# Row stacks of a 16-head attention written by DMAs inside SBUF instead of by selection matmuls, with three stack buffers and another choice of PSUM banks

## What was changed

- The stacks of a batch are written by 16 DMAs of SyncE's queue (`stack`), each from 64 partitions of `split` (one parity of the heads, one part, q or k) to 8 partitions of a stack (8 heads, 256 columns each, 64 KB). The columns of wq and wk are permuted on the host (`by_parity`), so that the 64 rows of a parity are neighbours. The selection matrices, `make_stacks` and the copies out of PSUM are gone.
- There are three stack buffers. The rows that stay (zeros, mask) are made once and copied to buffers 1 and 2 by eight DMAs (`copy_pads`); batch 3 uses buffer 0 again.
- `h2hi` and `h2lo` share the memory of `split`, `u` and `h2T` that of `early`. The stacks use 80 rows instead of 96.
- PSUM banks: each use takes, of the banks allowed to its kind, the one that has been unused longest, and banks 6 and 7 join those for turned rows and projections.
- The expert pairs begun up to slot 94, instead of up to slot 75, use the tanh form of the gate (one ScalarE table for all of them).
- Some steps move in the lists; s4, h1, f3, s5, p4 and k1 now come ahead of slot 0. GpSimd's work takes its place from the same list. Expert loads 2 to 4 are issued after the stacks of batches 0 to 2, the rest after those of batch 3.

```diff
 
-NSTACK = 2
+NSTACK = 3
 M_STEPS = [("mT0", 8, 8), ("mT1", 16, 16)]
 C_STEPS = [("uT0", 30, 30), ("uT1", 31, 31), ("cT", 33, 33), ("wo", 35, 35), ("square", 36, 36), ("h2", 37, 37),
            ("h2T", 40, 40), ("router", 42, 42)]
 ROUTE_STEPS = [("route_exp1", 42, 42), ("route_top", 44, 44), ("route_exp2", 44, 44), ("route_weights", 45, 45)]
-FIRST_STEPS = """f0 g0 xn0 f1 q0 g1 s0 xn1 s1 p0 q1 o0 p1 s2 o1 f2 s3 n0 p2 g2 h0 o2 xn2 p3 k0
-                 e0 q2 e1 o3 e2 w0 e3 n1""".split()
-MIXED_STEPS = {0: "s4 h1", 1: "f3", 2: "k1 s5", 3: "p4 g3", 4: "e4 xn3", 5: "o4 p5", 6: "e5 q3", 7: "o5 s6", 8: "e6 n2",
-               9: "p6 s7", 10: "e7 h2", 11: "o6", 12: "p7 k2", 13: "w1", 14: "o7", 16: "n3", 17: "e8", 19: "h3",
-               21: "e9 k3", 25: "e10", 29: "e11", 31: "w2", 33: "e12", 37: "e13", 41: "e14", 45: "e15", 47: "w3"}
+FIRST_STEPS = """f0 g0 xn0 f1 z0 q0 g1 s0 xn1 s1 p0 f2 q1 o0 p1 s2 g2 o1 s3 n0 p2 xn2 h0 o2 k0 p3 t0
+                 q2 o3 s4 n1 w0 f3 s5 h1 p4 k1""".split()
+MIXED_STEPS = {0: "g3 o4", 1: "p5 xn3", 2: "o5", 3: "q3 n2", 4: "s6", 5: "s7", 6: "h2", 7: "p6 w1", 8: "k2 o6 m0", 9: "p7",
+               10: "o7", 11: "n3 m1", 13: "h3", 15: "k3 m2 m3", 18: "m4", 27: "c3", 31: "w2", 42: "m5 m6 m7 m8", 47: "w3"}
+BANKS = {"turn": (0, 1, 6), "proj": (2, 3, 7), "sum": (4, 5), "misc": (4, 5)}
 EARLY_AT = {47: 1, 62: 1}
...
-def bank_uses(pairs):
-
-    place = {}
-    for banks, uses in pairs:
-        for n, use in enumerate(uses):
-            place[use] = (banks[n % len(banks)], n // len(banks))
+def bank_uses(kinds, uses):
+
+    place, taken, count = {}, {}, {}
+    for n, (kind, use) in enumerate(uses):
+        bank = min(kinds[kind], key=lambda i: taken.get(i, i - 8))
+        place[use] = (bank, count.get(bank, 0))
+        taken[bank], count[bank] = n, count.get(bank, 0) + 1
     return place
 
 
...
     NG = NH // 2
-    NSEL = 96
...
+    last_exp = SLOTS_A
 
...
-            pair_uses["misc"].append(("o", i))
+            uses.append(("turn", ("o", i)))
...
-        if stage == "e":
-            pair_uses["proj"] += [("stq", i), ("stk", i)]
+            uses.append(("proj", ("v2", i)))
...
-    place = bank_uses([((0, 1), pair_uses["turn"]), ((2, 3), pair_uses["proj"]),
-                       ((4, 5), pair_uses["sum"]), ((6, 7), pair_uses["misc"])])
+            uses.append(("sum", ("down", i)))
+    place = bank_uses(BANKS, uses)
...
-        sel_q, sel_k = sb("sel_q", [P, 2, NG, NSEL], F32R), sb("sel_k", [P, 2, NG, 64], F32R)
-        h2hi, h2lo = sb("h2hi", [D, NB * L], F32R), sb("h2lo", [D, NB * L], F32R)
+        h2hl = split[:].rearrange("p n h q s -> p (n h q s)").rearrange("p (h s) -> p h s", h=2)
+        h2hi, h2lo = h2hl[:, 0], h2hl[:, 1]
...
-        u = sb("u", [P, NQ, L])
+        u = early[:, 2 * NB * LK:2 * NB * LK + NQ * L].rearrange("p (g s) -> p g s", g=NQ)
...
         xn_ready, hs_ready, hi_ready = sem("xn_ready"), sem("hs_ready"), sem("hi_ready")
         nb_ready = sem("nb_ready")
...
+
+        def stack(eng, b, heads):
+
+
+            s = b % NSTACK
+            eng.wait_ge(hi_ready, b + 1)
+            is_read(eng, ("qk2", b))
+            if b >= NSTACK:
+                is_full(eng, ("exp", NH * (b - NSTACK + 1) - 1))
+            for p in heads:
+                for a in range(2):
+                    for c in range(2):
+                        r = 32 * p + 16 * a + 8 * c
+                        for qk, part, stack in ((0, a, q_st[r:r + 8, s]), (1, c, k_st[r:r + 8, s, p * NG:(p + 1) * NG])):
+                            rows = split[64 * p:64 * p + 64, b % 2, part, qk, :].bitcast(F32)
+                            eng.dma_start(stack.bitcast(F32), rows).then_inc(stacked[b], 16)
+
+        def copy_pads(sp, s):
+            words, maxima = k_st[:].bitcast(F32), q_st[:].bitcast(F32)
+            sp.dma_start(words[0:32, s, NG:], words[0:32, 0, NG:]).then_inc(padded[s], 16)
+            sp.dma_start(words[32:64, s, :NG], words[32:64, 0, :NG]).then_inc(padded[s], 16)
+            sp.dma_start(words[64:NSEL, s], words[64:NSEL, 0]).then_inc(padded[s], 16)
+            sp.dma_start(maxima[64:NSEL, s], maxima[64:NSEL, 0]).then_inc(padded[s], 16)
 
...
+                load_expert(sp, e)
+            sp.wait_ge(picks_ready, 2)
+            sp.wait_ge(pads_ready, 1)
+            for b in range(1, NSTACK):
+                copy_pads(sp, b)
+            stack(sp, 0, (0, 1))
+            for b in range(1, NSTACK):
+                stack(sp, b, (0, 1))
+            for e in range(NRAW, 5):
+                load_expert(sp, e)
+            stack(sp, NSTACK, (0, 1))
+            for e in range(5, NEXP):
                 load_expert(sp, e)
             for b in range(NB):
                 is_read(sp, ("down", max(n for n, it in enumerate(dense) if it[1] == b)))
...
-            step(nc.gpsimd.memset(sel_q[:].rearrange("p a g m -> p (a g m)").bitcast(F32), 0.0))
-            step(nc.gpsimd.memset(sel_k[:].rearrange("p a g m -> p (a g m)").bitcast(F32), 0.0))
...
-            def select_rows(part):
-
-                heads = ident[:].rearrange("p (g i d) -> p g i d", i=2, d=DH)
-                for i in range(2):
-                    one = heads[:, :, i].unsqueeze(2).broadcast_to([P, NG, 2, DH])
-                    rows_q = sel_q[:, part, :, 32 * i:32 * i + 32].rearrange("p g (a c d) -> p g a c d", a=2, c=2)
-                    nc.gpsimd.tensor_copy(rows_q[:, :, part], one).then_inc(sel_ready, 1)
-                    rows_k = sel_k[:, part, :, 32 * i:32 * i + 32].rearrange("p g (a c d) -> p g a c d", a=2, c=2)
-                    nc.gpsimd.tensor_copy(rows_k[:, :, :, part], one).then_inc(sel_ready, 1)
-
             def clear_pads(s):
                 words = k_st[:, s].bitcast(F32)
                 step(nc.gpsimd.memset(words[0:32, NG:], 0.0))
-                nc.gpsimd.memset(words[32:64, :NG], 0.0).then_inc(pads_ready, 1)
+                step(nc.gpsimd.memset(words[32:64, :NG], 0.0))
+                nc.gpsimd.memset(q_st[64:NSEL, s].bitcast(F32), 0.0).then_inc(pads_ready, 1)
                 pool.wait_ge(pads_ready, s + 1)
+
+            def clear_maxima(b):
+                is_full(pool, ("exp", NH * (b - NSTACK + 1) - 1))
+                pool.wait_ge(w_split, 5)
+                nc.gpsimd.memset(q_st[64:NSEL, b % NSTACK].bitcast(F32), 0.0).then_inc(pads_ready, 1)
+                pool.wait_ge(pads_ready, b - NSTACK + 2)
+
 
...
                 is_read(pool, ("h2T", b))
+                if b == 0:
+                    pool.wait_ge(stacked[2], 256)
+                    pool.wait_ge(stacked[3], 256)
...
-                split_weights(e)
-            for b in range(2, NB):
-                norm3(b)
...
+                        step(nc.gpsimd.tensor_scalar(bv_row, bv_row, tg[:, 0:1], None, ALU.mult))
+                    add_bias(i)
+                elif stage == "o" and i % TB == TB - 1:
+                    norm2(i // TB)
+                elif stage == "z":
+                    pool.wait_ge(norm1_out, 2)
+                    pool.wait_ge(xb_ready, 1)
+                    clear_pads(i)
+                elif stage == "t":
+                    tables()
+                elif stage == "m":
+                    split_weights(i)
+                elif stage == "c":
+                    clear_maxima(i)
+                elif stage == "a":
+                    for kind, b in read_at.get(i, []):
+                        if kind == "square":
+                            norm3(b)
+                        if kind == "h2T":
+                            split_h2(b)
 
 
         @block.scalar
...
-                    is_full(act, ("stk", 4 * (b - 2) + 3))
+                    act.wait_ge(stacked[b - 2], 256)
                 nc.scalar.copy(split[:, b % 2, 0].rearrange("p q s -> p (q s)"),
...
-            def stacks_out(i):
-                b, part = i // 4, i % 4
-                s, gs = b % NSTACK, 2 * part
-                if b >= NSTACK:
-                    is_full(act, ("exp", NH * (b - NSTACK) + 4 * part + 3))
-                if i == 0:
-                    act.wait_ge(pads_ready, 1)
-                if i == 4:
-                    act.wait_ge(pads_ready, 2)
-                if b > 0:
-                    is_full(act, ("stq", i))
-                    nc.scalar.copy(q_st[0:NSEL, s, gs:gs + 2, :].rearrange("p g s -> p (g s)"),
-                                   b_of(("stq", i))[0:NSEL]).then_inc(free(("stq", i)), 1)
-                is_full(act, ("stk", i))
-                for p in range(2):
-                    last = nc.scalar.copy(k_st[32 * p:32 * p + 32, s, p * NG + gs:p * NG + gs + 2, :].rearrange("p g s -> p (g s)"),
-                                          b_of(("stk", i))[32 * p:32 * p + 32])
-                    if p == 0:
-                        last.then_inc(k_half, 1)
...
                     use = ("mT", b, half)
                     is_full(act, use)
-                    rows = b_of(use)[64:NSEL, 0:L].unsqueeze(1).broadcast_to([32, NG // 2, L])
```

(125 more changed lines are left out.)

1 line of the change is left out of this document (removed).

## What the kernel has to compute

```python
x = x + jnp.tanh(g_xattn[0]) * _L0_xattn_ref(_layernorm(x), ctx_768, Wq, bq, Wk, bk, Wv, bv)
x = x + jnp.tanh(g_ffn[0]) * _L0_ffn_ref(_layernorm(x), norm1_w, norm2_w, wq, wk, wv, wo, router_w, ...)

def _L0_xattn_ref(image_features, text_features, Wq, bq, Wk, bk, Wv, bv):
    query = jnp.einsum('bqi,ih->bqh', image_features, Wq) + bq
    key = jnp.einsum('bkt,th->bkh', text_features, Wk) + bk
    value = jnp.einsum('bkt,th->bkh', text_features, Wv) + bv
    weights = jax.nn.softmax(jnp.einsum('bqh,bkh->bqk', query, key) * scale, axis=-1)
    return jnp.einsum('bqk,bkh->bqh', weights, value)

def _L0_ffn_ref(X, ...):                       # D_MODEL 128, N_HEADS 16, D_HEAD 8, N_EXPERTS 8, TOP_K 2, D_FF 256
    h = rmsnorm(X, norm1_w)
    q, k, v = ((h @ w).reshape(B, S, N_HEADS, D_HEAD) for w in (wq, wk, wv))
    attn = jax.nn.softmax(jnp.einsum('bshd,bthd->bhst', q, k) * D_HEAD ** -0.5, axis=-1)
    X = X + jnp.einsum('bhst,bthd->bshd', attn, v).reshape(B, S, d) @ wo
    h2 = rmsnorm(X, norm2_w).reshape(B * S, d)
    topw, topi = jax.lax.top_k(jax.nn.softmax(h2 @ router_w, axis=-1), TOP_K)
    combine = jnp.sum(jax.nn.one_hot(topi, N_EXPERTS) * jax.nn.softmax(topw, axis=-1)[..., None], axis=1)
    shared = swiglu(h2, sh_gate, sh_up, sh_down)
    eout = jnp.einsum('etf,efd->etd', jax.nn.silu(h2 @ e_gate) * (h2 @ e_up), e_down)   # every expert, every token
    return X + (shared + jnp.einsum('etd,te->td', eout, combine)).reshape(B, S, d)
```

## Where the time went without the edit

| | |
|---|---|
| median of 3 runs | 265.34 us (265.28 to 267.71) |
| the profiled execution's own time | 265.57 us |
| its span, first to last instruction | 263.8 us |
| mean granted TensorE clock | 0.941 of full speed |
| TensorE matmuls busy | 220.2 us (83%) |
| VectorE busy | 155.4 us (59%) |
| ScalarE busy | 134.0 us (51%) |
| GpSimd busy | 50.6 us (19%) |
| DMA traffic | 6.32 MB, the transfers issued by SyncE's queue 8.3% of 16 engines |

### Profiler output for the unedited kernel

The page is one execution under the profiler, slowest core; times in us unless marked ns, Lnnn a source line. Parts: engine busy times, 40 slices in busy tenths (PEclk is TensorE's granted clock), DMA queues, the critical chain, the costliest instruction groups (busy, mean ns, idle before and its releaser), DMA issues.

```text
span 263.8 us, 4600 instructions
## 1 busy us (share of the span) xinstructions
PE 220.2 (83%) x1671; PEld 187.5 (71%) x1671; DVE 155.4 (59%) x397; ACT 134.0 (51%) x249; POOL 50.6 (19%) x81
## 2 busy tenths in 40 slices
PE   7791677787867788799979859999999959999995
PEld 6461556465756556577676639888899949999995
DVE  2658515880776935357438796663556565555554
ACT  2942364415286678698868744555424732222220
POOL 6609301154210700001810530011002000000000
PEclk9998668986799999999999998999999989999999
DMA  5900000002020210000330000000000000000000
GB/s 135 278 3 0 1 2 0 0 0 65 0 60 0 66 56 1 2 0 2 82 98 2 0 2 0 0 2 4 1 22 0 0 2 20 2 1 21 1 2 20
DMA packets 5174, 6.32 MB, mean 24 GB/s; under 512 B 448, under 2 KB 3392, under 8 KB 5152
## 3 DMA queue, kind: packets, MB, share of 16 engines
q1 hardware_dynamic: 5152, 6.02, 8.3%
HBM read 5.50 MB, written 0.52 MB: 23 GB/s over the span
## 4 chain that ended last, share of the span: by engine, by line
PE 58%; ACT 16%; DVE 15%; issue 6%; POOL 4%; DVEq 0%; ACTq 0%; POOLq 0%
PE bank L1051 11%; PE bank L1040 6%; PE bank L1039 6%; PE bank L1041 6%; PE bank L1022 5%; PE bank L1007 4%; ACT k_st L501 4%; PE bank L930 3%; PE bank L996 3%; DVE mxs L782 3%; ACT k_st L438 2%; ACT ep L548 2%; PE bank L1060 2%; PE bank L867 2%; PE bank L891 2%
## 5 line engine op out<-in xcount | busy, mean ns | idle before, releaser
L782 DVE TENSOR_REDUCE mxs<-bank 128x2 f32<-128x512 f32 x64 | 43.1, 689 | 20.4 <-PE bank L996 19.6
L548 ACT ACTIVATE ep<-bank 128x512 f32<-128x512 f32 x64 | 37.6, 599 | 19.3 <-PE bank L1007 18.2
L1039 PE MATMUL bank<-h2hi,whi 128*128 128x256 f32 x144 | 44.0, 306 | 0.0
L1051 PE MATMUL bank<-down_s,early 128*128 128x128 f32 x288 | 39.3, 280 | 3.4 <-DVE early L802 3.3
L1040 PE MATMUL bank<-h2lo,whi 128*128 128x256 f32 x144 | 41.4, 288 | 0.0
L1041 PE MATMUL bank<-h2hi,wlo 128*128 128x256 f32 x144 | 41.0, 285 | 0.0
L1051 PEld LDWEIGHTS bank<-down_s,early 128*128 128x128 f32 x288 | 36.1, 196 | 4.0 <-DVE early L802 4.0
L996 PE MATMUL bank<-k_st,q_st 96*128 96x256 f32 x128 | 30.8, 322 | 6.5 <-DVE mxs L782 3.8
L568 ACT ACTIVATE early<-bank 128x512 f32<-128x512 f32 x28 | 16.6, 597 | 38.2 <-PE bank L1041 38.2
L802 DVE TENSOR_TENSOR early<-early,bank 128x512 f32<-128x512 f32 x28 | 19.2, 687 | 27.9 <-PE bank L1041 21.4
L1007 PE MATMUL bank<-q_st,k_st 96*128 96x256 f32 x128 | 28.5, 304 | 2.7 <-ACT k_st L501 1.2
(11 more groups left out here) (146 smaller groups left out, 341.9 us busy)
## 6 DMA issues: line engine op xcount, KB each, us to landing
raw<-expert_w SPq DMA_DIRECT2D x9, 256.0 KB, 2.8
down_s<-expert_w SPq DMA_DIRECT2D x9, 128.0 KB, 2.7
early<-ctx_T SPq DMA_DIRECT2D x1, 672.0 KB, 9.3
xs<-x_tiles SPq DMA_DIRECT2D x2, 256.0 KB, 5.1
out_dram<-x SPq DMA_DIRECT2D x4, 128.0 KB, 2.0
ffn_s<-ffn_w SPq DMA_DIRECT2D x1, 261.0 KB, 9.3
attn_s<-attn_w SPq DMA_DIRECT2D x1, 242.0 KB, 2.8
early<-ctx_T SPq DMA_DIRECT2D x1, 224.0 KB, 6.4
```

The costliest lines, as they stand in the source:

```text
L548: nc.scalar.activation(ep[:, n % NEP].rearrange("p t s -> p (t s)"), b_of(("exp", n))[:], ACT.Exp, scale=SCALE_H).then_inc(free(("exp", n) ...
L782: nc.vector.tensor_reduce(mxs[:, half % 2, :, 64 + h:65 + h], b_of(("max", n))[:].rearrange("p (t s) -> p t s", t=TB), AX_X, ALU.max).then ...
L1039: pe.matmul(bank, whi[:, fs], h2hi[:, hs], start=True, stop=False)
L1051: last = pe.matmul(b_of(("down", n))[:, j * D:(j + 1) * D], act_t[:, n % 2, f * L + j * P:f * L + (j + 1) * P], down_s[:, f, e * D:(e + 1) ...
```

## A guess before measuring

The prediction took TensorE's instruction stream to bound the kernel from the first head slot on. It summed 50 us ahead of slot 0, 115 and 84 to 249 us of span, 250 us of time, range 241 to 260.

## On the chip

Run time went down by 7.9%.

The kernel after takes 245.51 us (median of 4 runs, 245.03 to 245.65) against 266.52 us for the kernel before in the same session: ratio 0.9206, 95% interval 0.9141 to 0.9271. That is 21 us less, where 15 were forecast; the time lies in the forecast range.

What follows compares the result with a forecast made beforehand.

Steps and rivals of the forecast that it cites:

- Bound by TensorE's instruction stream: From the first head slot (about 46 us) on: TensorE sets the pace, busy 112.1 of 134 us, then 77 of 84.
- The removal of the selection matmuls: Head slots, three batches: 16.4 us of TensorE work go, from 17.8 us less one step of batch 0.
- on which scores and selection matmuls waited only now and then: Head slots: 14.9 us of ScalarE's copies go too; TensorE's scores and selection matmuls were said to wait on them only occasionally.
- The stage from slot 0 to the point 84 us ahead of the end: Head slots onward: 92.7 us of TensorE work plus 22 us idle, about 115 us instead of 134.
- the idle time, which the forecast held fixed: TensorE's idle time from slot 0 to the last 84 us: kept at 22 us.
- A loss ahead of slot 0: Before slot 0: issuing 16 DMAs takes 7 to 15 us, then landing; slot 0 starts near 50 us instead of 46.45.
- The rival for a slower kernel: Head slots: eight-partition writes take 35 us or more per batch, every batch waits, about 275 us; slower by over 1%: 0.08.
- The last 84 us the change leaves alone: Last 84 us, nearly all expert pairs: unchanged, apart from a few ScalarE table loads that the tanh form avoids.

## Review

### Why the prediction was right in its time and only in part in its reason

The main cause of the gain: the work of building the stacks left two engines at once, and the larger part of it was not TensorE's selection matmuls but ScalarE's copies out of PSUM. The copies stood in order with the exponentials, 21.9 us of them in the 90.2 us between slot 0 and the first expert pair. On the chain of work that ended last in the old kernel they had 11.8 us of that stage, the selection matmuls 6.4.

With stand-ins for both kinds of work put back, the new kernel took 258.8 us, so 13.3 of the 21 us came back. With the matmuls alone it took 253.9 (8.4 more), with the copies alone 259.0 (13.5 more). In the old kernel the same was seen from the other side, for two of the four batches: cutting the copies to almost nothing saved 6.6 us (260.5 us, ratio 0.9752 to the old kernel), cutting three quarters of the matmuls' columns 3.0 (264.1 us, 0.9887), and both 8.5 (258.7 us, 0.9682).

In one point the two sides differ. In the old kernel the gains nearly add; in the new one the matmuls cost 8.4 us alone and nothing beside the copies. The granted clock was not the same in these runs: between slot 0 and the first expert pair it was 0.75 on average with the copies alone and 0.87 with both, against 0.89 with neither. So this does not show that the matmuls were free in the old kernel, where that clock was 0.94.

Step by step:

- "Bound by TensorE's instruction stream" in the head slots: this step held only in part. It took a busy share of 84% for a bound. The removal of the selection matmuls was counted in full, 16.4 us. Put back alone into the new kernel, 96 lighter matmuls kept TensorE busy 11.2 us more and cost 8.4 us of time (253.9 us). Cut alone from the old one they went partly into idle time, which grew from 17.0 to 19.3 us. That the time came out right all the same is luck in part: the matmuls' removal gave less than counted, and the copies' removal, for which nothing was counted, made up for it.
- ScalarE's copies, "on which scores and selection matmuls waited only now and then": this was the wrong reading, and the main one. It also counted only one of the two lines of copies, 14.9 of 21.9 us. TensorE's rows name a copy as releaser for few microseconds, but the chain of work that ended last has 11.8 us of copies in this stage, more than of any other work (TensorE's scores have 11.2). Cutting 24 copies in the old kernel saved 6.6 us.
- What the copies cost in the new kernel is another matter. 36 copies put back alone brought it to 259.0 us, 13.5 more. In the profiled execution the stage grew by 13.9 us, and 11.3 of these are the same 418 matmuls running slower: 67.0 us busy instead of 55.7, at a mean granted clock of 0.75 instead of 0.89. TensorE, with waits of 1.5 and 1.9 us for ScalarE, ran only 2.0 to 2.5 of 4 us in most stretches ahead of the fall, then the clock was 1.2 GHz for 20 us. In the old kernel the clock was 1.00 in the last 60 us of the stage, so the copies did not cost it in this way there.
- The Trainium skill ("TensorE: Matmul & The Clock Gate", section "Why this matters for your kernels") has it that idle gaps between bursts of matmuls bring the clock back to half. The trace agrees: the new kernel's clock was 0.50 through the 7.8 us wait for the first stack, and 0.57 from 78 to 86 us, behind 4 us in which TensorE was busy for 0.12. The fall with the copies put back came behind shorter waits.
- The stage from slot 0 to the point 84 us ahead of the end was put at 115 us; it took 109.4 us, with 91.1 us of TensorE work (92.7 forecast) and 18.3 us idle (22 forecast). The terms were nearly right, and the idle time, which the forecast held fixed, fell by 4 us.
- A loss ahead of slot 0 was forecast, 46.45 to about 50 us: right. It came to 49.8. Issuing took 0.60 to 0.77 us per DMA, 10.6 us in all, but the data took longer, 19.1 us for the 1 MB, at a steady 64 GB/s. Reordering the DMAs so that successive ones go to partitions 16 apart raised this to 77 GB/s, brought slot 0 to 46.6 and the whole to 242.8 us. So the order of the eight-partition destinations sets part of that price.
- The Trainium skill ("SBUF — State Buffer", section "Door 1: The DMA port swizzle") puts eight neighbouring partitions, aligned to eight, on two of 16 ports at 27.2 GB/s each; an estimate from that page is 54 GB/s. The trace agrees in kind and not in size: 64 GB/s measured, 77 when neighbouring DMAs use other ports.
- The rival for a slower kernel, a stack that takes 35 us or more per batch, did not come: it took 19, sixteen slots took 23 on average (68.7 us for 48; 27 were assumed), and only batch 0 was waited for. The rival's own sum is off as well: 4 x 8 us on top of 250 is 282 us, not 275.
- "The last 84 us the change leaves alone": right, and for more than that. From the last head slot on both kernels took 102 us (102.3 and 102.1); the tanh form moved work from ScalarE to VectorE and no time.

Of the rest of the gain, the new bank rule is worth 3.3 us (248.8 us with the old pairs). What remains, 6.3 us between the new kernel with both stand-ins (258.8 us, ratio 0.9727) and the old one in the same session (265.1), covers the steps moved ahead of slot 0, GpSimd's place in the list and the banks again. It also covers that nobody waits for the stand-ins and that the matmuls among them are lighter than the real ones (0.12 us of busy time each, against 0.17). These were not told apart.

### What to carry to other kernels

Price a removed piece of work first by its share of the chain of work that ended last in that stage, not by the busy time of the busiest engine: an engine that is 84% busy, with 16% idle in small waits, can be held up by another one's in-order stream, and work removed from it comes back only in part (11.2 us of matmuls were worth 8.4 here). A list of waits names only the moment in which TensorE stood still, 10.8 us for all of ScalarE in the old kernel's slots; the chain showed 11.8 us of copies alone.

Put each half of the work back alone, and both, and cut each from the old kernel too. Compare the granted clock of the variants before adding up: here two halves that added up in the old kernel seemed not to in the new one, where one of them had lowered the clock.

### What the runs showed of the hardware

- Inside SBUF, 64 KB DMAs of 1 KB pieces to eight partitions ran at 64 GB/s, while plain loads reached 301 GB/s from 2 to 4 us in the old kernel; the order of the destinations alone changed the rate to 77 GB/s.
- SyncE issued each of these DMAs in 0.60 to 0.77 us, a batch in 10.6 us; for batch 0 these lay within the 19.1 us until the data had landed.
- After the fall of TensorE's clock in the kernel with the copies put back, its rows show the engine busy for all of every stretch of 4 us from 112 to 128 us, and the clock still stayed at 0.50.
